# Graph layer with linear attention and experts: word conversions spread over a product's tiles, segment pairs prepared three places ahead and redistributed over the attention steps, the key-value group placed behind the key product, first weights loaded at once

## The chip, the cores and the metric

One core of a Trainium2 chip runs the whole program. The metric is the time on the device in microseconds, the median of several runs. PE is TensorE, PEld its weight loads, DVE is VectorE, ACT is ScalarE, POOL is GpSimd and SP is SyncE, which here only issues DMAs.

## The reference, cut to what matters

```python
xn = layernorm(x)                                   # x: 2500 x 512
h_self = xn @ W_self.T + b_self
H_all = einsum('rod,nd->rno', W_rel, xn) + b_rel    # 16 relations
agg = segment_sum(H_all[rel, tails], heads) + segment_sum(H_all[rel + 8, heads], tails)   # 20000 edges
gnn = relu(h_self + agg)
u = layernorm(xn) * gamma + beta                    # linear attention on u
q, k, v = elu(q) + 1, elu(k) + 1, v                 # from u @ qkv_w.T + qkv_b, 8 heads
out = (q @ (k.T @ v)) / (q @ sum(k))                # then @ out_w.T + out_b + xn
x = x + gnn + attention
x = x + experts(layernorm(x))                       # top 2 of 8, with modulation
```

In the kernel the edge list has 42,500 entries (forward, backward, loops), sorted by target tile; each `pair` is two columns of 128 edges whose rows are gathered and summed into one tile of targets by one-hot products.

## The kernel before, in words

The rows of x lie in 20 tiles of 128. fp32 products are made of three passes: every operand is split into a high part (fp32r, made on ACT, `hi_...`) and a low part (the rest, made on DVE, `lo_...`). A product of one tile is 12 matmuls of 512 columns: four blocks of the inner dimension by high-high, high-low and low-high (`three`, L772).

**The start.** SP loads x in four groups of five tiles and the words (128x512 blocks of a weight; four make one weight) of product 0. DVE takes the statistics of a group (`group_stats`), POOL the power, ACT normalises the tiles (`norm`), PE transposes them (`x_tr`), ACT and DVE split the transposed tile (`x_lo` on DVE). Only two words are loaded ahead; the other two wait until DVE has made a low part.

**The products.** Seventeen products q (16 relations, and the self product as q = 8) run over the 20 tiles. DVE evicts every tile (`evict`, L1169) into one of four buffers of HS; SP stores it (L394). PE may be four tiles ahead of the evictions (`h_ev`). During q, the four words of product q+1 are loaded into the two places of Wraw and split; before, the splits stand on ACT at tiles 2, 7, 12, 17 and on DVE behind the evictions of tiles 3, 8, 13, 18 (L1170). PE starts a product when its four low words are there (L819). While products 1 to 4 run, DVE also sorts the edges, four operations of sorting per tile (`take(ops, 4)`). From product 9 on, 176 of the 372 pairs are interleaved with the products.

**The steps.** Then 44 steps of the attention, with 8 slots each, and the other 196 pairs. Step `it` has on PE: slot 0, the key-value group (`m_kv`, L856), two small products of the modulation (L862, steps 3 to 18) and the transposes of the next u tile (L868); slot 1, the key product in steps 2 to 21 (query product from step 22), with a bias matmul ahead of it (L830); slot 3, the value product, or the transposes of q (L894); slot 4, from step 25, the output product; slot 7, transposes and the q x (k.T v) group (L914). The last output product stands behind the steps. Pairs stand at slots 1, 3, 5, 7, 0, 4, in this order of filling.

A pair goes through four engines. POOL gathers two times 128 rows (`indirect_dma_start`, L567) into a ring of seven places; ACT copies the high part (`hi_pair`, L612); DVE writes the one-hot (L1175) and the low part (L1178), together `st_pre`; PE does four matmuls (`pair`, L799); DVE adds the bank to `acc` (`st_add`, L1184). There are two banks: pair n waits for the addition of pair n-2. ACT and DVE prepare the pair that PE takes two slots later; on DVE the addition of pair n-2 stands directly ahead of the preparation of pair n. Every engine works through its list in order.

u goes round a loop from step to step: `z_part` (ACT, slot 2), transposes (PE), `xm_part` (ACT, slot 5), its low part (`m_lo`, DVE, slot 6, behind the pair prepared in that slot), then the key or query product of a later step.

```python
def pair_of_step(it, s):
    if not 0 <= it < PSTEPS:
        return None
    a, b = ((NP - SA) * t // PSTEPS for t in (it, it + 1))
    places = sorted((1, 3, 5, 7, 0, 4)[:b - a])
    return SA + a + places.index(s) if s in places else None

def pair_after(it, s):
    return pair_of_step(it + (s + 2) // 8, (s + 2) % 8)
```

Of the kernel before, what the change touches and what calls it, by code (L numbers as in the profile page):

```python
# [13 lines left out]
P = 128  # L14
# [17 lines left out]
PSTEPS = 41  # L32
NX = 8
NI = 16
NSL = (2 * NPAD - NX) // P + NX
EPS = 1e-5
# [33 lines left out]

def cuts(st):

    return st % 2 if st < SA else (st - SA) % 4
# [23 lines left out]

def pair_of_step(it, s):

    if not 0 <= it < PSTEPS:  # L100
        return None
    a, b = ((NP - SA) * t // PSTEPS for t in (it, it + 1))
    places = sorted((1, 3, 5, 7, 0, 4)[:b - a])
    return SA + a + places.index(s) if s in places else None


def pair_after(it, s):

    return pair_of_step(it + (s + 2) // 8, (s + 2) % 8)


FIRST = [pair_of_step(0, s) for s in range(2) if pair_of_step(0, s) is not None]
# [9 lines left out]
def build(nc, x, src, dst, et, w_all, b_all, gam_col, bet_col, insT, gate, rmod, gamw, betw, out,  # L122
          hh_d, ht_d, xn_d, tab_d):
    with ExitStack() as ctx:
# [175 lines left out]
        def zmix(i):  # L300
            places = [xb[:, j, :] for j in (12, 13, 14, 15, 21)] + [UM[:, j, :] for j in (0, 1, 2, 3, 8, 9, 10, 11)] + \
                [Wraw[:, 0, :], Wraw[:, 1, :]] + [xb[:, j, :] for j in (24, 25, 26, 27, 20)]
# [32 lines left out]

        def load_w(sp, q, k):
            wait(sp, "w_lo", KC * q + k - 1)
            sp.dma_start(Wraw[:, k % 2, :], wsrc[KC * ORDER[q] + k]).then_inc(S(f"w_raw{k % 2}"), 16)

        def hi_w(act, q, k):  # L340
            act.wait_ge(S(f"w_raw{k % 2}"), 16 * (2 * q + k // 2 + 1))
            act.activation(hi_of(q, k), Wraw[:, k % 2, :], ACT.Copy).then_inc(S("w_hi"), 1)  # L342

        def lo_w(dve, q, k):
            dve.wait_ge(S("w_hi"), KC * q + k + 1)
            dve.tensor_tensor(lo_of(q, k), Wraw[:, k % 2, :], hi_of(q, k).bitcast(F32), ALU.subtract).then_inc(S("w_lo"), 1)  # L346
# [7 lines left out]
        def _(sp):  # L354
            def load_group(g):
                a, b = 5 * g, min(5 * g + 5, NT - 1)
# [6 lines left out]
            load_group(1)  # L363
            load_b(sp, ORDER[0], 0)
            for j, v in enumerate((src, dst, et)):
                sp.dma_start(eI[:, j, 0:ECOL], v[0:ECOL * P].rearrange("(p c) -> p c", p=P)).then_inc(S("e_in"), 16)
            for k in range(2, KC):
                load_w(sp, 0, k)
            for g in (2, 3):
                load_group(g)  # L370
            sp.wait_ge(S("x_pad"), 1)
            sp.dma_start(acc[0:N - (NT - 1) * P, (NT - 1) * D:NT * D], x[(NT - 1) * P:N, :]).then_inc(S("x_in3"), 16)
# [6 lines left out]
            for q in range(NQ):  # L379
                for i in range(NT):  # L380
# [8 lines left out]
                    if i == 9:  # L389
# [5 lines left out]
                    if q == 0 and i % 5 == 4:  # L395
                        g = i // 5
                        sp.wait_ge(S("xn_ok"), g + 1)
# [19 lines left out]
            def step(it, A=None, L=None, B=None, C=None, Q=None, U=None, O=None, V=None, Y=None):  # L417
# [3 lines left out]
                if it == 0:  # L421
                    for k in range(2):
                        load_w(sp, QV, k)
                    sp.wait_ge(S("h_ev"), NT * NQ)
                    load_b(sp, WV, 0)
                    for k in range(2, KC):
                        load_w(sp, QV, k)
                    for h in range(HB):
# [1152 lines left out]
```

## Time and profile before

| | |
|---|---|
| median of 3 runs | 2203.46 us (2200.48 to 2204.74) |
| the profiled execution's own time | 2207.67 us |
| its span, first to last instruction | 2205.8 us |
| busy: PE, PEld, DVE, ACT, POOL | 2009.3 (91%), 1556.4 (71%), 1776.4 (81%), 733.7 (33%), 1357.0 (62%) us |
| mean granted clock of PE | 0.960 of full speed |
| the chain that ended last | PE 68%, DVE 17%, DMA 4%, POOL 4%, issue 4%, ACT 2% |

The products take from about 19 to 1263 us, the steps from 1263 to 1897 us, and the experts the rest. A granted clock of 1.00 is 2.4 GHz, 0.50 is 1.2 GHz. A row's count is that of the records, and its length that of one instruction or of a merged run of them; matmuls overlap, so that the distance between starts, not the length of one, is what a matmul costs.

### The profile page before, as it was taken

What the parts mean: (1) busy time and instruction counts of PE and PEld (TensorE: products, weight loads), DVE (VectorE), ACT (ScalarE), POOL (GpSimd) and SP (SyncE); (2) the same over time, 40 slices, a digit from 0 to 9 for tenths busy, and PEclk for the clock granted to TensorE, in tenths of its full rate; (3) what the DMA queues carried; (4) which work ended last, traced back from release to release, by engine and by line L of the source; (5) the groups of instructions that cost most, each with busy time, mean ns of one, the idle gap of its engine ahead of it and who ended that gap; (6) DMA issues with size and microseconds to landing.
All of it is one profiled execution on the core that took longest, in us unless ns stands there. A gap on an engine that the chain in (4) does not pass through costs nothing.

```text
span 2205.8 us, 29291 instructions
## 1 busy us (share of the span) xinstructions
PE 2009.3 (91%) x9264; PEld 1556.4 (71%) x9264; DVE 1776.4 (81%) x3579; ACT 733.7 (33%) x1027; POOL 1357.0 (62%) x1205
## 2 busy tenths in 40 slices
PE   5999899999999999999999968988879998648997
PEld 4878777777778888788888746666657777536882
DVE  5698988898888888788888878777889999785447
ACT  3200000000003333333333356566667776451110
POOL 1006777777717777777777778777787776005650
PEclk9999999999999999999999989999999999868995
DMA  5523222222117777787778787776666667344548
GB/s 209 183 106 120 97 100 92 87 73 92 54 43 239 248 241 231 239 245 240 234 250 243 225 233 241 230 215 211 185 207 213 207 214 176 113 155 134 163 146 291
DMA packets 175632, 398.51 MB, mean 181 GB/s; under 512 B 35752, under 2 KB 36136, under 8 KB 175480
## 3 DMA queue, kind: packets, MB, share of 16 engines
q0 software_dynamic: 77776, 220.47, 35.1%
q1 hardware_dynamic: 97704, 176.16, 22.5%
q8 instruction: 77, 1.26, 0.2%
q14 instruction: 75, 0.61, 0.1%
HBM read 283.99 MB, written 112.53 MB: 180 GB/s over the span
## 4 chain that ended last, share of the span: by engine, by line
PE 68%; DVE 17%; DMA 4%; POOL 4%; issue 4%; ACT 2%; DVEq 1%; SPq 0%; ACTq 0%; POOLq 0%
PE ps L774 16%; PE ps L776 16%; PE ps L775 16%; PE ps L804 6%; PE ps L805 5%; PE ps L796 4%; POOL G L567 2%; DVE Gr L1178 2%; POOL xb L567 2%; DVE HS L1169 2%; PE ps L862 1%; DVE G L1101 1%; DVE xTl L1178 1%; DMA G<-h_heads,tbl 1%; PE ps L989 1%
## 5 line engine op out<-in xcount | busy, mean ns | idle before, releaser
L774 PE MATMUL ps<-Wh,xTh 128*128 128x512 f32 x1600 | 643.9, 402 | 16.9 <-DVE Wl L346 10.4
L775 PE MATMUL ps<-Wl,xTh 128*128 128x512 f32 x1600 | 630.0, 394 | 0.0
L776 PE MATMUL ps<-Wh,xTl 128*128 128x512 f32 x1600 | 629.8, 394 | 0.0
L567 POOL DMA_INDIRECT G<-h_heads,tbl x366 | 457.7, 1251 | 212.9 <-issue 119.1
L542 POOL DMA_INDIRECT table_scratch<-msg x333 | 331.4, 995 | 220.9 <-DVE msg L1108 119.6
L612 ACT ACTIVATE spp<-G 128x1024 fp32r<-128x1024 f32 x232 | 245.4, 1059 | 430.8 <-PE ps L805 223.4
L774 PEld LDWEIGHTS ps<-Wh,xTh 128*128 128x128 f32 x1600 | 303.7, 190 | 86.6 <-DVE Wl L346 11.2
L776 PEld LDWEIGHTS ps<-Wh,xTl 128*128 128x128 f32 x1600 | 303.2, 189 | 65.7
L775 PEld LDWEIGHTS ps<-Wl,xTh 128*128 128x128 f32 x1600 | 303.6, 190 | 62.8
L1169 DVE TENSOR_TENSOR HS<-ps,brd 128x512 f32<-128x512 f32 x320 | 220.6, 689 | 157.2 <-PE ps L776 146.8
L1184 DVE TENSOR_TENSOR acc<-ps,acc 128x512 f32 x372 | 255.0, 686 | 69.9 <-PE ps L805 60.6
L567 POOL DMA_INDIRECT G<-h_tails,tbl x210 | 256.1, 1219 | 68.6 <-issue 57.6
L1178 DVE TENSOR_TENSOR Gr<-G,spp 128x1024 fp32r<-128x1024 f32 x232 | 283.1, 1220 | 13.7 <-ACT spp L612 13.3
L804 PE MATMUL ps<-spp,ohr 128*128 128x512 f32 x548 | 226.0, 412 | 38.6 <-DVE Gr L1178 26.3
L342 ACT ACTIVATE Wh<-Wraw 128x512 fp32r<-128x512 f32 x80 | 49.8, 624 | 564.1 <-DMA Wraw<-in_w_all 444.7
L567 POOL DMA_INDIRECT xb<-h_tails,tbl x162 | 194.1, 1198 | 52.3 <-issue 45.0
L805 PE MATMUL ps<-Gr,ohr 128*128 128x512 f32 x464 | 183.7, 396 | 0.0
L804 PEld LDWEIGHTS ps<-spp,ohr 128*128 128x128 f32 x548 | 103.8, 190 | 76.9 <-DVE Gr L1178 37.0
L796 PE MATMUL ps<-G 128*128 128x372 f16 x666 | 121.1, 322 | 0.1
L1175 DVE TENSOR_TENSOR ohr<-iotaf,tbl 128x256 fp32r<-128x256 f32 x274 | 116.2, 424 | 0.0
L1122 DVE TENSOR_SCALAR G<-G 128x128 f16<-128x128 f16 x333 | 112.6, 338 | 0.0
L804 PE MATMUL ps<-xTh,xTl 128*128 128x512 f32 x196 | 83.8, 428 | 28.3 <-DVE Gr L1178 18.7
(291 smaller groups left out, 2927.4 us busy)
## 6 DMA issues: line engine op xcount, KB each, us to landing
h_heads<-HS SPq DMA_DIRECT2D x160, 256.0 KB, 2.0
h_tails<-HS SPq DMA_DIRECT2D x160, 256.0 KB, 3.7
Wraw<-in_w_all SPq DMA_DIRECT2D x84, 256.0 KB, 4.0
xb<-xn_scratch SPq DMA_DIRECT2D x60, 256.0 KB, 4.3
G<-h_heads SPq DMA_DIRECT2D x40, 256.0 KB, 4.5
xb<-in_betw SPq DMA_DIRECT2D x32, 256.0 KB, 4.5
G<-h_heads,tbl POOLq DMA_INDIRECT x366, 4.6
table_scratch<-msg POOLq DMA_INDIRECT x333
```

Of the source, the lines that this page charges most:

```text
L542: pool.indirect_dma_start(out=tab_d, out_offset=bass.IndirectOffsetOnAxis(ap=adr[:, c:c + 1], axis=0), in_=pay[:, c, :], in_offset=None).t ...
L567: pool.indirect_dma_start(out=raw(st)[:, j, :], out_offset=None, in_=hh_d if st < SH else ht_d, in_offset=bass.IndirectOffsetOnAxis(ap=tbl ...
L612: act.activation(high(st), raw(st), ACT.Copy).then_inc(S("st_hi"), 1)
L774: a = pe.matmul(ps, lh(k), rh(k), start=first and k == 0, stop=False)
L775: a = pe.matmul(ps, lh(k), rl(k), start=False, stop=False)
L776: a = pe.matmul(ps, ll(k), rh(k), start=False, stop=k == KC - 1)
L796: a = pe.matmul(psb[5 + j][:, 0:TH], so_p[:, c % SO, j, :], so_t[:, c % SO, :], start=c == 0, stop=c == EC - 1)
L804: pe.matmul(ps, hot(st)[:, j, :], high(st)[:, j, :], start=j == 0, stop=False)
L805: a = pe.matmul(ps, hot(st)[:, j, :], low(st)[:, j, :], start=False, stop=j == 1)
L1169: dve.tensor_tensor(to, psb[i % HB][:], brd[:, q % 2, :], ALU.add).then_inc(S("h_ev"), 1)
L1178: dve.tensor_tensor(low(st), raw(st), high(st).bitcast(F32), ALU.subtract).then_inc(S("st_lo"), 1)
L1184: dve.tensor_tensor(acc[:, bass.ds(col, D)], pair_bank(st)[:], acc[:, bass.ds(col, D)], ALU.add).then_inc(S("st_ad"), 1)
```

## The change

1. **Start.** x is loaded in five groups, of 2, 3, 5, 5 and 5 tiles; all four words of product 0 are loaded at once, two of them into places of HS that are not yet in use. ACT normalises single tiles, three ahead of the transposes, and the transposes wait for their tile alone.
2. **Words.** The words of the next product are split at tiles 1, 5, 9, 13 (ACT) and 2, 6, 10, 14 (DVE); in product 0 at tiles 6, 9, 12, 15 and 7, 10, 13, 16. The fourth word is loaded at tile 8 in place of 9.
3. **Pairs.** 43 steps hold pairs in place of 41, in shares: steps 0 to 3 hold 2, 2, 3 and 4, steps 4 to 21 hold 5 or 6 (101 in all), steps 22 and 23 three each, steps 24 to 42 hold four, once five (78). They are prepared three places ahead: on DVE the addition of pair n-3 stands ahead of the preparation of pair n.
4. **Order in a key-value step.** The key-value group, the modulation's products (now steps 6 to 21) and the transposes move from slot 0 to slot 2, behind the key product; from step 22 on the transposes are at slot 0 as before.
5. **Value weight and biases.** The value words are split one by one in slots of steps 0 and 1 and no longer all ahead of step 0. Of the bias rows only the key's is loaded and made at step 1; the others are loaded at step 8 and made in steps 16 and 17. The query words move to steps 10 to 14, the modulation's loads to steps 4 to 19. The output words are loaded at steps 19, 20, 23, 24 (before: 19 to 22) and split in steps 22, 22, 24, 25.
6. Two of the places that hold the attention's results move to `brd`, and the wait for all pairs stands at result 17 instead of 15.

```diff
-PSTEPS = 41
+PSTEPS = 43
+LEAD = 3
+XG = ((0, 2), (2, 5), (5, 10), (10, 15), (15, 20))
+def words_at(q):
+    return (6, 9, 12, 15) if q == 0 else (1, 5, 9, 13)
+def pairs_before(it):
+    share = [4, 4, 6, 8] + [11] * 18 + [6, 6] + [8] * (PSTEPS - 24)
+    return SA + (NP - SA) * sum(share[:it]) // sum(share)
 def pair_of_step(it, s):
-    a, b = ((NP - SA) * t // PSTEPS for t in (it, it + 1))
+    a, b = pairs_before(it), pairs_before(it + 1)
     places = sorted((1, 3, 5, 7, 0, 4)[:b - a])
-    return SA + a + places.index(s) if s in places else None
+    return a + places.index(s) if s in places else None
 def pair_after(it, s):
-    return pair_of_step(it + (s + 2) // 8, (s + 2) % 8)
+    return pair_of_step(it + (s + LEAD) // 8, (s + LEAD) % 8)
...
+        def raw_w(q, k):
+            return HS[:, k, :] if q == 0 and k >= 2 else Wraw[:, k % 2, :]
         def load_w(sp, q, k):
-            wait(sp, "w_lo", KC * q + k - 1)
-            sp.dma_start(Wraw[:, k % 2, :], wsrc[KC * ORDER[q] + k]).then_inc(S(f"w_raw{k % 2}"), 16)
+            if q:
+                wait(sp, "w_lo", KC * q + k - 1)
+            sp.dma_start(raw_w(q, k), wsrc[KC * ORDER[q] + k]).then_inc(S(f"w_raw{k if q == 0 else k % 2}"), 16)
...
                     if i == 4:
                         load_w(sp, q + 1, 2)
-                    if i == 9:
+                    if i == 8:
                         load_w(sp, q + 1, 3)
...
+                if it == 1:
                     sp.wait_ge(S("h_ev"), NT * NQ)
+                    for h in range(HB):
+                        sp.wait_ge(S(f"h_out{h}"), 16 * NREL * NT // HB)
+                    sp.dma_start(HS[:, 0, :], b_all[WK:WK + 1, :].to_broadcast([P, D])).then_inc(S("b_rows"), 16)
...
+                if 10 <= it < 14:
+                    load_w(sp, QQ, it - 10)
+                if it in (19, 20, 23, 24):
+                    load_w(sp, QO, (19, 20, 23, 24).index(it))
...
-                if 19 <= it < 23:
-                    load_w(sp, QO, it - 19)
...
-                        if i in (0, 4, 9):
-                            norm((0, 4, 9).index(i) + 1)
+                        for n in ((), (2, 3, 4))[i] if i < 2 else range(i + 3, min(i + 4, NT)):
+                            norm(n)
...
-                    if i % 5 == 2:
+                    if i in words_at(q):
                         wait(act, "h_pe", NT * q)
-                        hi_w(act, q + 1, i // 5)
+                        hi_w(act, q + 1, words_at(q).index(i))
...
-                if it == 0:
-                    for k in range(KC):
-                        hi_w(act, QV, k)
...
+                    if s in (4, 6) and it < 2:
+                        hi_w(act, QV, 2 * it + s // 2 - 2)
...
-                    if s == 0 and C is not None:
+                    if s == 2 and C is not None:
...
-                    if s == 0 and 3 <= it <= 18:
+                    if s == 2 and 6 <= it <= 21:
...
-                    if s == 0 and A is not None:
+                    if s == (2 if it < 22 else 0) and A is not None:
...
...
-                        if i in (1, 6):
-                            group_stats(2 + i // 5)
-                        if i in (3, 8):
+                        if i in (2, 6, 11):
                             nb0(2 + i // 5)
                         if i + 1 < NT:
                             x_lo(i + 1)
+                        if i == 0:
+                            nb0(1)
+                        if i in (1, 5, 10):
+                            group_stats(2 + i // 5)
...
-                if i % 5 == 3:
-                    lo_w(dve, q + 1, i // 5)
+                if i - 1 in words_at(q):
+                    lo_w(dve, q + 1, words_at(q).index(i - 1))
...
                     if st is not None:
-                        if st >= SA + 2:
-                            st_add(st - 2)
+                        if st >= SA + LEAD:
+                            st_add(st - LEAD)
                         st_pre(st)
+                    if s in (5, 7) and it < 2:
+                        lo_w(dve, QV, 2 * it + s // 2 - 2)
...
-                    if s == 6 and 1 <= it < 4:
-                        bias_row(it - 1)
+                    if s == 6 and it in (1, 16, 17):
+                        bias_row(max(it - 15, 0))
```

## Rows read from the trace of the kernel before

**Rows 1.** Busy time by stretch: us, then PE, PEld, DVE, ACT, POOL, clock, DMA, GB/s
```profile
88.00:300.00 212.00, 201.63 (x870) 166.01 (x869) 180.89 (x363) 9.55 (x16) 99.30 (x94) 0.96 0.36 120
1260.00:1315.00 55.00, 33.03 (x119) 21.06 (x119) 41.13 (x73) 25.52 (x36) 37.89 (x32) 0.81 0.82 237
1315.00:1600.00 285.00, 256.75 (x1143) 187.88 (x1142) 226.41 (x328) 179.52 (x270) 222.06 (x183) 1.00 0.71 216
1640.00:1875.00 235.00, 214.14 (x1066) 172.03 (x1066) 223.75 (x351) 166.91 (x259) 177.18 (x150) 0.99 0.70 202
```

**Rows 2.** Timeline of the first 52 us: start, us, engine, line, count, idle before
```profile
6.81 3.06 DVE L1035 BATCH_NORM_STATS2 stn<-acc 128x6 f32<-128x512 f32 x5 [6.81 <-DMA acc<-in_x]
...
12.45 3.63 ACT L600 ACTIVATE acc<-acc,nb,rs 128x512 f32<-128x512 f32 x5 [3.63 <-DVE nb L1049]
...
18.87 0.79 PE L774 MATMUL ps<-Wh,xTh 128*128 128x512 f32 x1 [0.71 <-DVE xTl L1053]
...
28.86 0.80 PE L774 MATMUL ps<-Wh,xTh 128*128 128x512 f32 x1 [4.41 <-DVE xTl L1053]
...
51.96 0.50 PE L774 MATMUL ps<-Wh,xTh 128*128 128x512 f32 x1 [1.40 <-DVE xTl L1053]
```

**Rows 3.** Timeline, PE and DVE, where products 2 and 4 begin
```profile
151.55 0.80 PE L774 MATMUL ps<-Wh,xTh 128*128 128x512 f32 x1 [3.80 <-DVE Wl L346]
...
265.65 0.69 DVE L1169 TENSOR_TENSOR HS<-ps,brd 128x512 f32<-128x512 f32 x1
...
268.70 0.69 DVE L1169 TENSOR_TENSOR HS<-ps,brd 128x512 f32<-128x512 f32 x1
269.31 0.68 DVE L346 TENSOR_TENSOR Wl<-Wraw,Wh 128x512 fp32r<-128x512 f32 x1
...
270.05 0.79 PE L774 MATMUL ps<-Wh,xTh 128*128 128x512 f32 x1 [6.58 <-DVE Wl L346]
```

**Rows 4.** Timeline, ACT and PE, up to the first key product
```profile
1276.36 0.63 ACT L342 ACTIVATE Wh<-Wraw 128x512 fp32r<-128x512 f32 x1 [4.75 <-DMA Wraw<-in_w_all]
...
1282.28 0.80 PE L804 MATMUL ps<-spp,ohr 128*128 128x512 f32 x1 [11.50 <-DVE Gr L1178]
...
1304.59 0.47 PE L830 MATMUL ps<-HSr,xTl 128*128 128x512 f32 x1 [1.88 <-DVE xTl L1343]
```

**Rows 5.** Timeline, DVE and PE, in the key and value steps
```profile
1312.46 0.69 DVE L1184 TENSOR_TENSOR acc<-ps,acc 128x512 f32 x1 [1.47 <-PE ps L805]
...
1313.40 1.22 DVE L1178 TENSOR_TENSOR xTl<-xb,spp 128x1024 fp32r<-128x1024 f32 x1
...
1314.68 0.50 PE L804 MATMUL ps<-spp,ohr 128*128 128x512 f32 x1 [1.42 <-DVE xTl L1178]
...
1316.70 1.88 PE L862 MATMUL ps<-xb 128*8 128x512 f32 x4
1318.51 0.66 PE L868 MATMUL ps<-ident,xb 128*128 128x128 f32 x4
...
1501.40 0.39 PE L830 MATMUL ps<-HSr,xTl 128*128 128x512 f32 x1
...
1516.75 0.40 PE L830 MATMUL ps<-HSr,xTl 128*128 128x512 f32 x1
```

**Rows 6.** Line 567: count, ns min/median/max, first and last start
```profile
L567 POOL DMA_INDIRECT G<-h_tails,tbl x210: 952/1127/2420, 1291.9 to 1851.6; - x105
```

**Rows 7.** Timeline, PE, in step 22
```profile
1613.35 0.80 PE L804 MATMUL ps<-xTh,xTl 128*128 128x512 f32 x1 [7.19 <-DVE Gr L1178]
```

**Rows 8.** Timeline, PE: steps 22, 25, 40 and the last output product
```profile
1600.43 0.47 PE L830 MATMUL ps<-HSr,xTl 128*128 128x512 f32 x1
...
1647.52 0.39 PE L830 MATMUL ps<-HSr,xTl 128*128 128x512 f32 x1
...
1859.63 0.40 PE L830 MATMUL ps<-HSr,xTl 128*128 128x512 f32 x1
...
1893.98 0.50 PE L830 MATMUL ps<-HSr,xTl 128*128 128x512 f32 x1 [1.41 <-DVE xTl L1276]
```

More of the change, by code:

```diff
@@ L595, in _, with norm @@
             ch = Chain(act, "act_ch")
-            def norm(g):
-                act.wait_ge(S("nb0"), g + 1)
-                for i in range(5 * g, 5 * g + 5):
-                    a = act.activation(at(i), at(i), ACT.Identity, bias=nb[:, i:i + 1], scale=rs[:, i:i + 1])
-                a.then_inc(S("xn_ok"), 1)
+            def norm(i):
+                act.wait_ge(S("nb0"), 1 + sum(i >= a for a, _ in XG[1:]))
+                act.activation(at(i), at(i), ACT.Identity, bias=nb[:, i:i + 1], scale=rs[:, i:i + 1]).then_inc(S("xn_ok"), 1)
             def hi_pair(st):
@@ L616, in _ @@
             norm(0)
+            norm(1)
             hi_w(act, 0, 2)
@@ L698, in step @@
                         xm_part(A)
+                    if s == 5 and it == 24:
+                        hi_w(act, QO, 2)
                     if s == 6 and V is not None:
@@ L883, in step @@
                         proj(psb[2][:], 0, QQ, "m_k", bias=1)
+                    if s == 2 and C is not None:
+                        pe.wait_ge(S("m_k3"), C + 1)
+                        pe.wait_ge(S("m_v"), C + 1)
+                        for k in range(KC):
+                            c = slice(k * P, (k + 1) * P)
+                            a = pe.matmul(pkv[:, k, 0:P + 2], kt[:, c], vx[:, k, :], start=False, stop=False, skip_group_check=True)
+                        a.then_inc(S("m_kv"), 1)
+                    if s == 2 and 6 <= it <= 21:
+                        for c in range(2 * (it - 6), 2 * (it - 5)):
+                            e, k = c // KC, c % KC
+                            pe.wait_ge(S(f"bw_in{c % 4}"), 16 * (c // 4 + 1))
+                            pe.matmul(psb[7][0:NX, :], ibr[:, e, k, :], bw[:, c % 4, :],
+                                      start=False, stop=False, skip_group_check=True).then_inc(S("bw_used"), 1)
+                    if s == (2 if it < 22 else 0) and A is not None:
+                        pe.wait_ge(S("m_z"), A + 1)
+                        wait(pe, "m_hi", A)
+                        for k in range(KC):
+                            a = pe.transpose(psb[4][:, k * P:(k + 1) * P], zz[:, k * P:(k + 1) * P], ident[:])
+                        a.then_inc(S("m_tr"), 1)
                     if s == 3 and B is not None:
@@ L1308, in step @@
             def step(it, A=None, L=None, B=None, C=None, Q=None, U=None, O=None, V=None, Y=None):
-                if it == 0:
-                    for k in range(KC):
-                        lo_w(dve, QV, k)
                 for s in range(8):
```

129 lines of the change are left out of this document (57 added, 72 removed).

## The prediction, made before the change was run

> **What bounds the kernel now.** I read the page's slices and chain first (PE 91% busy, 68% of the chain), then the busy time by stretch, then the waits of PE in each stretch, then the timelines around the longest waits. In the products PE is full but for a few holes. In the steps it is not, and no one engine is: in the key-value steps 28 of 285 us of PE are idle while DVE has 226 of 285 and POOL 222 plus its gaps; in the query-output steps DVE has 224 of 235 [rows 1]. POOL leaves 0.30 us between gathers, so 150 gathers in the last stretch cost (177.2/150 + 0.30) x 2 = 2.96 us a pair, and about 3.0 us in the stretch before it [rows 1]. A gather takes anything from 0.95 to 2.4 us [rows 6]. So a step has three lanes of almost one length, and the order in which they wait for one another decides.
>
> **The start.** DVE begins when five tiles have landed (6.81); from the end of the statistics (9.87) to normalising (12.45) it is 2.6 us, and the first product stands at 18.87 behind five normalised tiles and two late words [rows 2]. With two tiles: landed at about 4.5 (bounds 2.7, two fifths of 6.81, and 6.81), statistics 2 x 0.61, then 2.6, two tiles of 0.73, two words on ACT and DVE (1.9), the split tile (1.2): 12.0 to 12.9, I take 12. Gain 6.8. The wait of 4.41 at tile 1 goes; a group of five statistics (3.06 and 0.6) now stands ahead of the split of tile 3, behind the normalising of tile 5 on ACT, and costs 2.2: gain 2.2. The product at 28.86 ran at 1.2 GHz (0.80 us for its first matmul against 0.50 at 51.96) [rows 2]; that is 12 matmuls at 0.43 in place of 0.23, gain 2.4. Against it: in product 0 SP now stands at tile 4 for a word place that DVE frees only at tile 7. Behind it wait the stores of tiles 4 to 7 and the 1,280 KB of normalised rows, and DVE's evictions 8 and 9 wait for these stores (four buffers). With the statistics of tile 10 behind that, tiles 7 and 12 wait 1.2 and 3.4 us where before tile 7 waited 1.40 [rows 2]: loss 3.2. Sum of the start: 8 us gained (range 3 to 12, depending on the landing and on the stores).
>
> **The words.** Sorting makes a tile 3.05 us long on DVE (265.65 to 268.70) [rows 3] against 12 x 0.23 = 2.76 on PE, so DVE falls behind, and the last word, tied to the eviction of tile 18, comes at 151 and 269.31: PE waits 3.80 and 6.58 us and then runs its first 12 matmuls or so at half clock (0.80 and 0.79 us) [rows 3], 2.3 and 2.7 us more. Bound to tile 14 the word comes 12 us earlier and both waits go: 15.4 us. But DVE stays behind; without the pause PE meets its bound of four tiles ahead of the evictions. DVE's own list then sets the pace until the sorting of the half ends: laid out from these rows, the eviction that frees the ninth tile of product 2 comes at 170.0 where PE would be at 169.7, and in product 4 the same happens at 279.0 against 277.1. I take 6.0 + 7.3 = 13 us (range 10 to 15.4). From product 9 on, one tile earlier for the first word costs nothing: ACT waits there for gathers anyway, and DVE's preparation has 1 us of slack; if that cover is gone it is 1 us for each of 8 products.
>
> **The beginning of the steps.** All four value words, two of them late (ACT waited 4.75), hold DVE and ACT, and PE stands 11.50 us; the first key product comes at 1304.59 [rows 4] with ten pairs done. Afterwards only four pairs, one bias row and no words are ahead of it. What is late next is the second u tile, whose load SP issues only after `z_part`, and the words loaded behind the key's bias: I get 1287 (between 1282 and 1293). 17.6 us earlier, but with six pairs fewer.
>
> **A key-value step.** Before, with five pairs: 15.35 us (1501.40 to 1516.75) [rows 5]. My reckoning for it: on DVE an addition is 0.60, a preparation 1.46 (1312.46 to 1313.40 is the addition and the one-hot, the low part is 1.13 more); from a pair's start to its addition 1.2 us; from the low part's start to the pair 1.28 [rows 5]; on PE a matmul is 0.23 (201.63/870) [rows 1], so a pair 0.91, key 3.08 (13 and a start), value 2.72; pair and group together 2.02, so the group 1.0, and modulation 1.81 (1316.70 to 1318.51) [rows 5]; transposes 0.4, four quarters of a matmul and their starts. From the start of the value product: first pair at 2.7, its addition 3.9, the preparation of the fourth 4.85, that pair at 6.1 (1.6 us of waiting; 1.42 in the row), then group, modulation, transposes, pair, key, pair: 15.2. So the layout explains the row. Those 3.2 us of group, modulation and transposes stand where DVE prepares the next step's pair and the u tile; they are its cover.
>
> Afterwards this work stands between key and value product, where DVE has little left to do. From the start of the value product, six pairs: pair 3 at 2.72, DVE idle until its addition at 3.92; then DVE has, in one line, three additions, three preparations, `kt`, and the last preparation with addition and the low part of u behind it (0.60 + 1.46 + 0.60 + 1.46 + 0.60 + 0.60 + 1.46 + 0.60): 11.3, and the key product starts at 11.4. PE's own work in this time is 2.72 + 5 x 0.91 = 7.3. Key, pair, group, modulation, transposes: 7.2 more. The step is 18.65 us; with five pairs the same line gives 16.85. That the preparation is three places ahead does not help, because the addition of pair n-3 stands ahead of it. Steps 4 to 21 hold 101 pairs. Step 2 is 15.3 (low clock at its key product), 3 is 14.2, 4 and 5 without modulation 15.0 and 16.8; steps 6 to 21, ten of 18.65 and six of 16.85, are 287.6, and two bias rows ahead of the low part of u 4.7. Step 22 begins at 1287 + 61.3 + 292.3 = 1640.6, 40 us later than the 1600.43 of before [rows 8], with 112 pairs done and not 105.
>
> **Steps 22 to 43.** In step 22 SP had stood behind an output word, the next u tile came late, and PE waited 7.19 us [rows 7] and ran slow after it; with the words at steps 23 and 24 this goes. Step 22 with three pairs, the end of the group and two words is 11.8 on DVE, 23 is 10, 24 is 11.5, 25 is 13. Then four pairs a step in place of 4.8. Before: (1859.63 - 1647.52)/15 = 14.14 us a step [rows 8], which is 4.8 x 2.96, POOL's pace. Now POOL needs 12.1, DVE 4 x 2.1 and 3.6 for the rest 12.0, PE 11.7; three lanes at one length lose some, I take 12.4 (bounds 12.1 and the 14.14 of before): 16 x 12.4 = 198.4. Step 42 starts at 1885, the last output product 17 us later at 1902, against 1893.98 [rows 8]. Steps together: 8 us lost.
>
> **The sum.** -8 - 13 + 8 = -13 us on the profiled execution's 2207.67 (span 2205.8, 1.9 us around it). The median of the runs is 4.2 us below that execution: 2203.5 - 13 = 2190. About 0.2%, 4.4 us, is what a measurement of this kernel can tell from no change.
>
> **Rivals.** (a) *The gathers pace the key-value steps.* If DVE is not held as I have laid out, POOL is: 5.6 x 3.0 = 16.8 us a step in place of 17.95, 18 steps, 21 us less: 2169. For it: with its gaps POOL was taken for 222.1 + 183 x 0.30 = 277 of 285 us before [rows 1]. Against it: the line of DVE work is in order, and its layout met the row of before to 1%. The Trainium skill, page SBUF — State Buffer, section Who interferes with whom, has DVE and GpSimd exclude each other at a shared port pair for a whole instruction when DVE is in a two-port mode. The spread from 0.95 to 2.4 us agrees in kind [rows 6]; if every gather took the least of it, a pair would be 2.5 us and POOL's step 14.1, so that by the page the pace of rival (a) exists only through that exclusion. (b) *Slower: the query-output steps keep their length.* DVE was 95% busy there [rows 1], and three preparations ahead put a pair's work in front of `o_lo`, for which the transposes of q wait. If they stay at 14.14 us, 16 x 1.7 = 28 us more: 2218. It decides from 13.2 us a step (0.8 x 16 = 13) on. Against it: 14.14 is POOL's pace for 4.8 pairs, and `o_lo` comes 0.3 us late by my layout. (c) *The start does not come out.* Stores and splits of product 0 take back what the early tiles bring, and the sorting bound takes more: 12 us less gain, 2202, no change.
>
> **Chances.** The forecast 0.48 (own range 2178 to 2202), (a) 0.26, (b) 0.15, (c) 0.11. Faster: nine tenths of the forecast, all of (a), a third of (c): 0.73. Slower: (b) and a little of the others: 0.17. Same: 0.10. The range must reach (a) with its own spread and (c), and leaves out most of (b): 2163 to 2208.
>
> **What would show it.** The first product at about 12 us; no PE wait at the start of products 2 and 4, and short ones some tiles later; the first key product near 1304.6 - 21 - 17.6 = 1266; key products 18.7 and 16.9 us apart in steps 6 to 21, with three PE waits of 1 to 2 us in each, ahead of the pairs 7 and 0 and of the key product, all released by DVE, and DVE near 75% busy; query products 12.4 apart from step 26; no 7 us wait in step 22. I am wrong if key products are 17 us apart or less, with ACT waiting for gathers; if query products are over 13.2 apart; or if PE in product 0 waits longer than 6 us in all after its first matmul.

## The result: slower by 1.2%, and the profile after

The changed kernel takes 2232.1 us (median of four runs, 2227.4 to 2232.8) against 2204.1 us for the kernel before in runs on the same chip. The ratio is 1.0124, with an interval of 1.011 to 1.0137. The forecast was 2190 us, with a range up to 2208: wrong, and on the wrong side. The profiled execution spans 2230.4 us against 2205.8.

The busy time by stretch comes first again (columns as in [rows 1], same stretches). Line numbers of after are higher: the three products are L801 to L803 (before L774 to L776), the pairs L830 and L831 (L804, L805), the key, query and output products' first matmul L856 (L830), the addition of a pair L1208 (L1184), one-hot and low part L1199 and L1202, the low part of a u or x tile L1371 and L1077.

```profile
88.00:300.00 212.00, 210.09 (x926) 169.47 (x925) 191.12 (x407) 10.00 (x16) 102.36 (x97) 1.00 0.37 125
1260.00:1315.00 55.00, 38.44 (x146) 29.28 (x147) 33.38 (x49) 25.92 (x41) 29.89 (x29) 0.78 0.68 182
1315.00:1600.00 285.00, 234.84 (x916) 161.22 (x916) 201.62 (x292) 151.14 (x223) 200.77 (x165) 0.92 0.66 199
1640.00:1875.00 235.00, 220.71 (x1116) 178.87 (x1116) 221.37 (x356) 174.93 (x280) 160.88 (x153) 0.99 0.70 209
```

Products 1 to 4 are full now (PE 210.09 of 212 us, before 201.63). In the last row PE is busy for 220.71 us in place of 214.14, though the first 14 us of that stretch still belong to the key-value steps of the changed kernel. The loss stands in the third row: in the key-value steps every engine is busy for less time than before, PE 22 us less, DVE 25 us and POOL 21 us less, and the granted clock is 0.92 where it was 1.00. That looks like engines waiting for one another, and not like one engine with too much to do; the runs below test it.

Where the time went, by marks that both traces have (the last eviction of the products on DVE, the first key product, the first query product, the last output product):

| stretch | before, us | after, us | difference | forecast |
|---|---|---|---|---|
| start to the last eviction | 1261.8 | 1247.4 | -14.4 | -21 |
| from there to the first key product | 42.8 | 27.3 | -15.5 | -17.6 |
| the 20 key-value steps | 295.8 | 379.3 | +83.5 | +57.8 |
| query-output steps, to the last output product | 293.6 | 265.1 | -28.5 | -32.2 |
| sum | | | +25.1 | -13 |

The table compares the two profiled executions. All four signs are right; the loss in the key-value steps is larger than forecast by 25.7 us, and the three gains together are 12.4 us smaller.

One key-value step of six pairs in the timeline of after, PE and DVE (start, us, engine, line, tiles, count, idle before and its releaser); it answers to [rows 5]:

```profile
1386.71 0.47 PE L801 MATMUL ps<-Wh,xTh 128*128 128x512 f32 x1
...
1390.77 0.69 DVE L1208 TENSOR_TENSOR acc<-ps,acc 128x512 f32 x1 [4.81 <-PE ps L831]
...
1392.84 0.69 DVE L1208 TENSOR_TENSOR acc<-ps,acc 128x512 f32 x1
...
1393.67 0.47 PE L830 MATMUL ps<-xTh,xTl 128*128 128x512 f32 x1 [0.90 <-DVE acc L1208]
...
1394.91 0.69 DVE L1361 SCALAR_TENSOR_TENSOR xb<-xb 128x512 f32<-128x512 f32 x1
1395.51 0.69 DVE L1208 TENSOR_TENSOR acc<-ps,acc 128x512 f32 x1
...
1396.34 0.47 PE L830 MATMUL ps<-xTh,xTl 128*128 128x512 f32 x1 [1.51 <-DVE acc L1208]
...
1397.64 0.68 DVE L1371 TENSOR_TENSOR xTl<-xb,xTh 128x512 fp32r<-128x512 f32 x1
...
1398.38 0.49 PE L856 MATMUL ps<-HSr,xTl 128*128 128x512 f32 x1 [0.87 <-DVE xTl L1371]
...
1400.28 0.63 PE L802 MATMUL ps<-Wl,xTh 128*128 128x512 f32 x1
...
1400.71 0.63 PE L803 MATMUL ps<-Wh,xTl 128*128 128x512 f32 x1
```

The value product starts at 1386.71. DVE sits idle for 4.81 us, because everything it still has to do hangs on the first pair behind that product, and then works in one line up to the low part of u at 1397.64. The key product follows 11.67 us after the value product; the layout had said 11.4. PE waits 0.90, 1.51 and 0.87 us on the way. What the layout did not have is the last two rows: their starts are 0.43 us apart, not 0.23. Behind the three waits the granted clock is down at 1.2 GHz from 1399.0 to about 1402, and the 13 matmuls of the key product take 4.67 us where they take 3.08 at full clock:

```profile
1398.40:1402.30 3.90, 3.90 (x10) 3.07 (x11) 3.90 (x6) 0.00 (x0) 2.99 (x4) 0.56 0.66 190
1402.30:1405.00 2.70, 2.70 (x17) 2.23 (x17) 0.94 (x3) 0.00 (x0) 2.09 (x3) 1.00 0.49 156
```

(The same columns as above; the clock is the third figure from the right, 0.56 and then 1.00.) Of the 16 key products of steps 6 to 21, eleven start at such a clock (0.50 to 0.70 in their first 3.2 us), and all four of steps 2 to 5 (0.50 to 0.57). The same waits don't always lead to it: ahead of the key products at 1323.32 and at 1417.16 PE waits 0.42, 1.50 and about 0.86 us both times, and the one runs at half clock and the other not:

```profile
1417.10:1420.50 3.40, 3.34 (x15) 2.76 (x16) 3.40 (x7) 0.99 (x1) 2.49 (x4) 1.00 0.68 196
1323.30:1326.60 3.30, 3.28 (x9) 2.56 (x10) 3.30 (x6) 1.06 (x1) 2.39 (x4) 0.57 0.69 202
```

The start, timeline of PE and DVE of after, for [rows 2]:

```profile
12.31 0.80 PE L801 MATMUL ps<-Wh,xTh 128*128 128x512 f32 x1 [1.54 <-DVE xTl L1077]
...
26.42 0.58 PE L801 MATMUL ps<-Wh,xTh 128*128 128x512 f32 x1 [2.31 <-DVE xTl L1077]
...
49.67 0.69 DVE L1193 TENSOR_TENSOR HS<-ps,brd 128x512 f32<-128x512 f32 x1 [1.99 <-DMA h_heads<-HS]
...
53.74 0.69 DVE L1193 TENSOR_TENSOR HS<-ps,brd 128x512 f32<-128x512 f32 x1 [1.83 <-DMA h_heads<-HS]
...
61.57 0.79 PE L801 MATMUL ps<-Wh,xTh 128*128 128x512 f32 x1 [3.02 <-DVE xTl L1077]
```

The first product comes at 12.31, and the wait of 2.31 us at tile 3 is there. Two evictions wait 1.99 and 1.83 us for stores, and PE then waits 3.02 us and goes on at half clock (0.79 us for its first matmul). Half clock follows the shorter wait too, as the stretches behind the two waits show (columns as above, the clock third from the right):

```profile
26.40:31.20 4.80, 4.78 (x16) 3.83 (x17) 1.31 (x3) 1.13 (x2) 0.00 (x0) 0.64 0.16 62
61.50:67.50 6.00, 5.93 (x16) 4.66 (x17) 3.46 (x12) 1.97 (x4) 0.00 (x0) 0.50 0.93 333
```

### The profile page after: what moved, and what is told of

It is laid out like the page before. It is cut to its first block, busy times and chain, and to the rows that moved or that the text cites. A ratio compares the mean times of both kernels' runs of the same rounds, so it can differ in the third digit from the quotient of the medians.

```text
span 2230.4 us, 29310 instructions
## 1 busy us (share of the span) xinstructions
PE 2040.5 (91%) x9264; PEld 1567.4 (70%) x9264; DVE 1772.5 (79%) x3581; ACT 729.9 (33%) x1027; POOL 1336.4 (60%) x1206
## 4 chain that ended last, share of the span: by engine, by line
PE 69%; DVE 20%; issue 4%; DMA 2%; ACT 2%; DVEq 1%; POOL 1%; SPq 0%; ACTq 0%; POOLq 0%
PE ps L801 16%; PE ps L802 16%; PE ps L803 16%; PE ps L830 6%; PE ps L831 6%; PE ps L822 4%; DVE HS L1193 2%; DVE Gr L1202 2%; DVE acc L1208 1%; DVE G L1125 1%; PE ps L902 1%; DVE xTl L1202 1%; DVEq L1205 1%; PE ps L856 1%; PE ps L1015 1%
## 5 line engine op out<-in xcount | busy, mean ns | idle before, releaser
L801 PE MATMUL ps<-Wh,xTh 128*128 128x512 f32 x1600 | 653.7, 409 | 8.5 <-DVE xTl L1077 7.9
L802 PE MATMUL ps<-Wl,xTh 128*128 128x512 f32 x1600 | 636.8, 398 | 0.0
L803 PE MATMUL ps<-Wh,xTl 128*128 128x512 f32 x1600 | 635.9, 397 | 0.0
L801 PEld LDWEIGHTS ps<-Wh,xTh 128*128 128x128 f32 x1600 | 308.2, 193 | 81.7 <-DVE xTl L1077 9.2
L803 PEld LDWEIGHTS ps<-Wh,xTl 128*128 128x128 f32 x1600 | 307.5, 192 | 68.4
L1208 DVE TENSOR_TENSOR acc<-ps,acc 128x512 f32 x372 | 254.8, 685 | 86.8 <-PE ps L831 77.0
L592 POOL DMA_INDIRECT G<-h_tails,tbl x210 | 238.1, 1134 | 109.3 <-PE ps L831 55.7
L1202 DVE TENSOR_TENSOR Gr<-G,spp 128x1024 fp32r<-128x1024 f32 x232 | 282.9, 1219 | 15.8 <-ACT spp L635 15.8
L830 PE MATMUL ps<-spp,ohr 128*128 128x512 f32 x548 | 224.5, 410 | 27.3 <-DVE acc L1208 25.6
L592 POOL DMA_INDIRECT xb<-h_tails,tbl x162 | 188.7, 1165 | 90.2 <-PE ps L831 49.0
L831 PE MATMUL ps<-Gr,ohr 128*128 128x512 f32 x464 | 184.1, 397 | 0.0
L830 PEld LDWEIGHTS ps<-spp,ohr 128*128 128x128 f32 x548 | 103.8, 189 | 66.7 <-issue 29.5
L1199 DVE TENSOR_TENSOR ohr<-iotaf,tbl 128x256 fp32r<-128x256 f32 x274 | 117.0, 427 | 0.0
L830 PE MATMUL ps<-xTh,xTl 128*128 128x512 f32 x196 | 80.6, 411 | 33.2 <-DVE acc L1208 32.9
```

The lines of the kernel that those rows point to most:

```text
L592: pool.indirect_dma_start(out=raw(st)[:, j, :], out_offset=None, in_=hh_d if st < SH else ht_d, in_offset=bass.IndirectOffsetOnAxis(ap=tbl ...
L801: a = pe.matmul(ps, lh(k), rh(k), start=first and k == 0, stop=False)
L802: a = pe.matmul(ps, lh(k), rl(k), start=False, stop=False)
L803: a = pe.matmul(ps, ll(k), rh(k), start=False, stop=k == KC - 1)
L830: pe.matmul(ps, hot(st)[:, j, :], high(st)[:, j, :], start=j == 0, stop=False)
L831: a = pe.matmul(ps, hot(st)[:, j, :], low(st)[:, j, :], start=False, stop=j == 1)
```

## The experiments

Theory 1 was that the new place of the K V group, the modulation and the transposes takes away the work that PE did while DVE prepared the next pair and the u tile, and that DVE's line then sets the step. Its rivals: six pairs are too many whatever the order, the gathers set the pace, or the clock is the cost and not the line. Each run is given with its ratio to the kernel before, measured beside it; the median of that kernel was 2202.5 to 2206.3 us in the different groups of runs, so that a few us between two runs of different groups say nothing by themselves.

| run | us | ratio | interval |
|---|---|---|---|
| changed kernel | 2232.1 | 1.0124 | 1.011 to 1.0137 |
| 1 start and words only | 2192.3 | 0.9941 | 0.9917 to 0.9964 |
| 2 changed, group in front | 2177.7 | 0.9875 | 0.9852 to 0.9898 |
| 3 changed, twelve fillers | 2312.8 | 1.0488 | 1.0464 to 1.0512 |
| 4 changed, low part of u first | 2228.1 | 1.0100 | 1.0075 to 1.0125 |
| 5 changed, three fillers | 2215.8 | 1.0058 | 1.0042 to 1.0075 |
| 6 changed, even share | 2235.9 | 1.0145 | 1.0128 to 1.0162 |
| 7 as 2, two places ahead | 2183.2 | 0.9914 | 0.9898 to 0.9931 |
| 8 before, new order only | 2251.4 | 1.0224 | 1.0207 to 1.0241 |
| 9 as 2, word loads later | 2179.5 | 0.9881 | 0.9864 to 0.9897 |
| 10 as 9, feature map first | 2181.3 | 0.9883 | 0.9866 to 0.9900 |
| 11 as 10, five pairs | 2171.6 | 0.9847 | 0.9828 to 0.9866 |
| 12 as 9, five pairs | 2167.1 | 0.9839 | 0.9822 to 0.9856 |

**Run 1: start and words alone.** The kernel before with the change's parts for groups of statistics, first weights and places of the words; the steps' code is that of before.

> The kernel before with two parts of the change alone: the early groups of statistics with all first weights loaded at once, and the words of the products spread over tiles 1, 5, 9 and 13 (6, 9, 12 and 15 in product 0). The 44 steps are those of before. My account: both parts bring what I forecast for them, 8 + 13 = 21 us, and the steps keep their length: 2183 us (2178 to 2188), the first key product near 1284. Rival: the relation products end 21 us earlier but the steps, paced by DVE and the gathers, give it back: 2195 or more.

2192.3 us, a gain of 12 us. The last eviction comes at 1248.7 (13.1 us earlier than before) and the first key product at 1293.1. The steps keep their lengths: 15.3 us for most key-value steps. So almost nothing is given back in the steps; the start and the words bring about 13 us and not 21, and the expectation of 2178 to 2188 is missed by the part of the forecast that did not come.

**Run 2: the group in front.** Only PE's order changes:

```diff
-                    if s == 2 and C is not None:
+                    if s == 0 and C is not None:
...
-                    if s == 2 and 6 <= it <= 21:
+                    if s == 0 and 6 <= it <= 21:
...
-                    if s == (2 if it < 22 else 0) and A is not None:
+                    if s == 0 and A is not None:
```

(and the block stands ahead of the key product, as before the change)

> The changed kernel, with the K V group, the modulation's products and the u transposes put back ahead of the key product on PE (slot 0, as before the change); pairs, lead, words and biases as changed. Theory 1 (that work was the cover for DVE's line ahead of the key product): the 20 key-value steps fall from 18.96 us to the pace of the gathers, 16.8 to 17.2, so 35 to 43 us less, 2189 to 2197, and key products run at full clock. Theory 2 (six pairs are too much for DVE and POOL in any order): steps of 18.5 us or more, 2223 to 2235.

2177.7 us, 54 us below the changed kernel with the same pairs, lead, words and biases. In its profiled execution (2186.2 us, the slowest of the four) the 20 key-value steps take 328.6 us in place of 379.3, 50.7 less where 35 to 43 were expected: steps 6 to 21 bring 43.4 of it, and steps 2 to 5 another 7.3. From step 4 on all key products run at full clock. Busy time of the key-value stretch in this kernel and in the changed one, 1330 to 1600:

```profile
1330.00:1600.00 270.00, 239.67 (x1010) 166.06 (x1011) 218.07 (x312) 163.31 (x238) 215.77 (x179) 0.99 0.73 224
```

```profile
1330.00:1600.00 270.00, 222.63 (x869) 152.10 (x868) 190.03 (x276) 142.17 (x209) 190.50 (x156) 0.92 0.66 198
```

With the group in front the clock is 0.99, and POOL does 179 gathers and not 156. Its own waits there, 1330 to 1590, for this kernel (columns: engine, tile, line, what it waited for, us, times, longest):

```profile
POOL G L592 <- issue: 27.4, 90, 0.3
POOL xb L592 <- issue: 21.3, 70, 0.3
POOL G L592 <- PE ps L831: 2.1, 7, 0.3
```

and for the changed kernel:

```profile
POOL G L592 <- PE ps L831: 22.3, 10, 4.7
POOL G L592 <- issue: 22.2, 73, 0.3
```

In the changed kernel POOL stands and waits for PE to use up a pair. With the group in front it has no pause but its own 0.3 us per gather, and (215.77/179 + 0.30) x 2 = 3.01 us a pair makes 16.9 us for the 5.6 pairs of a step: steps 6 to 21 take 16.8 us in the mean. Rival (a) of the forecast thus describes this kernel, and is false for the one it was made for.

What makes a gather long can be read in the same trace. Two gathers, and the operation of DVE beside which the second one begins:

```profile
1402.58 0.95 POOL L592 DMA_INDIRECT xb<-h_tails,tbl  x1 [0.30 <-issue]
...
1405.03 1.21 DVE L1202 TENSOR_TENSOR xTl<-xb,xTh 128x1024 fp32r<-128x1024 f32 x1
1405.30 1.76 POOL L592 DMA_INDIRECT G<-h_tails,tbl  x1 [0.30 <-issue]
```

The gather at 1405.30 begins while DVE makes a pair's low part (L1202), which ends at 1406.24, and ends itself 0.83 us after that. Between 1330 and 1600 this holds with few exceptions: the 85 gathers that began during such a low part took 1.47 us in the mean, which is what was left of it and 0.83 us more, and the other 93 took 0.98; the low part took 1.21 to 1.25 us in any case. Had the 85 taken 0.957 us, the median of the others, they would have been 43.6 us shorter in all. DVE's work thus lengthens the gathers that pace this kernel.

**Runs 3 and 5: fillers in PE's waits.** Ahead of pair 7, of pair 0 and of the key product, in steps 6 to 21, PE multiplies zeros into a bank of the K V sums, which leaves the sums as they are:

```diff
+                    if 6 <= it < 22:
+                        for _ in range({7: 1, 0: 1, 1: 1}.get(s, 0)):
+                            pe.matmul(psb[5][:], on[:, 0:P], on, start=False, stop=False, skip_group_check=True)
```

Run 3 had 3, 6 and 3 in place of 1, 1 and 1.

> The changed kernel with twelve matmuls of 512 columns of zeros added in each of steps 6 to 21, into a bank of the K V sums: three where PE waits ahead of pair 7, six ahead of pair 0, three ahead of the key product (0.23 us each, 2.8 us in a step whose three waits are 3.3 us). Nothing waits less for DVE. If the granted clock that falls after these waits costs 1.85 us of a step, the step falls by that: 16 steps, 25 to 30 us less, about 2204. If DVE's line sets the step whatever PE's clock is, the time stays at 2230 to 2236.

2312.8 us: it tested nothing, as the filler was sized wrongly. `on` is plain f32 and not fp32r, and the trace has two records of 0.45 us for each such matmul, so that twelve are 10.8 us of work in a step. PE was full (268.7 of 270 us) at clock 1.00 and steps were 24 to 25.2 us long. What it did show is that PE at work keeps its clock here.

> The changed kernel again with products of zeros where PE waits in steps 6 to 21, but one in each of the three places and not three, six and three: the run before showed that each of them is four passes of 0.23 us, about 0.9 us, so that three fill the waits (0.90, 1.51, 0.87 us) nearly. If half clock after the waits costs 1.85 us in a step of six pairs, key products run at full clock and the 16 steps lose 20 to 30 us: 2202 to 2212. If the clock is on no path, 2230 to 2236.

2215.8 us, 16 us below the changed kernel, though PE does 2.7 us more work a step. The trace of run 5, the stretch in question and one key product's (its clock third from the right):

```profile
1330.00:1600.00 270.00, 254.90 (x1008) 165.72 (x1006) 197.78 (x287) 150.61 (x222) 201.83 (x163) 1.00 0.68 209
...
1413.90:1417.00 3.10, 3.10 (x14) 2.58 (x15) 3.10 (x6) 1.06 (x1) 2.29 (x3) 1.00 0.63 190
```

Key products are now 18.9 and 17.2 us apart (eight of the former and five of the latter among steps 6 to 21): the 18.65 and 16.85 that the forecast had, 0.3 us longer. Steps 6 to 21 take 294.8 us in place of 312.1, 17.3 us less, about 1.6 for each of the eleven slow key products, and that is the whole gain. So 17.3 us of the changed kernel's loss are half clock in these steps. The trace has two records of 0.45 us for each filler where the expectation speaks of four passes of 0.23; both are 0.9 us, and the records don't tell how many passes lie in them.

**Run 4: the low part of u first.** On DVE, at slot 6, the low part of u stands ahead of the pair's addition and preparation.

```diff
                 for s in range(8):
+                    if s == 6 and A is not None:
+                        dve.wait_ge(S("m_hi"), A + 1)
+                        dve.tensor_tensor(mxl(0), xmf, mxh(0).bitcast(F32), ALU.subtract).then_inc(S("m_lo"), 1)
                     st = pair_after(it, s)
```

> The changed kernel with one move on DVE: at slot 6 the low part of the next u tile, for which the key product waits, comes ahead of the addition and preparation of the pair behind the key product. Theory 1 (DVE's serial line ahead of the key product sets the step): the key product starts 2.06 us earlier in each step, the pair behind it is still ready in time, 30 to 40 us less, 2192 to 2202. Theory 2 (total work of DVE or POOL sets the step): the wait moves to another pair and the time stays within 5 us of 2232.

2228.1 us: no gain beyond 4 us, so this form of theory 1 missed. The timeline of PE says why:

```profile
1396.12 0.47 PE L830 MATMUL ps<-xTh,xTl 128*128 128x512 f32 x1 [0.90 <-DVE acc L1208]
1399.39 0.47 PE L830 MATMUL ps<-xTh,xTl 128*128 128x512 f32 x1 [2.11 <-DVE acc L1208]
1400.81 0.63 PE L856 MATMUL ps<-HSr,xTl 128*128 128x512 f32 x1
```

The wait ahead of the key product (0.87) is gone, and pair 0, which stands ahead of it on PE, waits 2.11 us in place of 1.51. It waits for an addition (L1208), not for its own low part. In that execution (2236.2 us, the slowest of the four) the key-value steps are 10 us shorter than in the changed kernel and the query-output part 10 us longer. There are two banks for pairs, so pair n needs the addition of pair n-2; with three places ahead that addition stands on DVE behind the preparation of pair n, and the low part of u had now been put in front of it too. The line is DVE's, but its last link ahead of the key product is this addition.

**Run 6: even share.** `pairs_before` is 196 pairs over 41 steps again.

> The changed kernel with the pairs spread evenly over 41 steps again (4.8 a step), all else as changed. The forecast's term for six pairs in a key-value step: these fall from 18.8 to about 17 us a step, 33 us less in all, and the query-output steps go from 12.1 back to about 14 us, 30 us more; the first steps have 2 to 3 pairs more each, 5 us. So 2225 to 2238: the share is no part of the loss. If six pairs are what makes the step long, and the query-output steps stay under 13 us, 2205 or less.

2235.9 us, as theory 1 had it. The 20 key-value steps take 342.8 us in place of 379.3 and the rest to the last output product 290.8 in place of 265.1, and the first key product comes 17 us later. The share moves time between stretches and changes the sum by 4 us. Here 12 of the 16 key products of steps 6 to 21 ran at full clock, most of them behind waits of 0.42, 1.50 and 0.86 us.

**Run 7: two places ahead** (`LEAD = 2`, on the kernel of run 2).

> The kernel with the group in front (2177.7 us), and pairs prepared two places ahead as before the change, not three. With three ahead the addition of pair n-2, whose bank pair n needs, stands on DVE behind the preparation of pair n; with two ahead it stands in front of it, and the low part of pair n follows it. Theory: DVE's line grows by one preparation behind an addition, but in this order the gathers pace the key-value steps, so the time stays within 6 us of 2178. Rival: three ahead is what lets DVE run without a wait: 2195 or more.

2183.2 us against 2177.7, within the 6 us expected; the two intervals just meet at 0.9898. The 20 key-value steps take 328.7 us here and 328.6 in run 2. What the lead of three is worth, if anything, is a few us and not shown.

**Run 8: the new order on the kernel before.** The edit of run 2 the other way round, and nothing else of the change.

> The kernel before with one part of the change alone: K V group, modulation and u transposes behind the key product on PE. Pairs two ahead and evenly spread, old start and words. If this order uncovers DVE's line also with 4.8 pairs a step: key-value steps of about 17 us in place of 14.8 to 15.3 and a clock below 1, 30 to 45 us more, 2234 to 2249. If only six pairs and three ahead make the line long: within 5 us of 2204.

2251.4 us, 49 us slower than before. The 20 key-value steps take 343.6 us in place of 295.8, most of them 17.1 to 17.3 us with five pairs, and 12 of the 16 key products of steps 6 to 21 ran at full clock (1.00). Those of steps 2 to 5 and the other four ran wholly or partly at half clock, and all 20 together took about 13 us more than before the edit. So of the 47.8 us about 13 are clock and 35 the line, by this estimate. The time is 2 us above the range expected. The preparation is two places ahead here, so the loss doesn't need the lead of three. So this one part costs 49 us on the kernel before (run 8) and 54 on the changed one (run 2 against it), and the rest of the change is a gain of about 26 us. No run moved the group, the modulation's products or the transposes alone, so which of the three counts for how much is open.

**Run 9: word loads later in product 0**, on the kernel of run 2.

```diff
-                    if i == 4:
+                    if i == (4 if q else 8):
                         load_w(sp, q + 1, 2)
-                    if i == 8:
+                    if i == (8 if q else 11):
                         load_w(sp, q + 1, 3)
```

> The kernel with the group in front (2177.7 us), and in product 0 SP issues the loads of the last two words at tiles 8 and 11, not 4 and 8. It then doesn't stand at tile 4 until DVE has freed a word place at tile 7, and the stores behind it leave in time. If these late stores are what took the missing part of the start's gain: no wait of DVE's evictions for stores, the wait of 3.02 us at tile 12 shorter than 1 us, product 0 ends at 83 to 86 us in place of 89.4, and the time is 3 to 6 us lower. If DVE's statistics alone hold tile 12, it waits as before and the time stays.

DVE's waits from 30 to 90 us in the changed kernel:

```profile
DVE HS L1193 <- PE ps L803: 15.0, 10, 3.5
DVE HS L1193 <- DMA h_heads<-HS: 3.8, 2, 2.0
```

and in run 9:

```profile
DVE HS L1193 <- PE ps L803: 15.4, 12, 3.5
DVE xTl L1077 <- ACT xTh L647: 3.0, 8, 0.4
```

The waits for stores are gone and product 0 ends at 85.0 us in place of 89.4 (89.1 in run 2). PE's wait at tile 12 is 1.50 us (under 1 us was expected, so DVE's own work holds that tile as well), and its next matmul takes 0.50 us, full clock. The products end 6.8 us earlier than in run 2, 4.7 earlier than in the changed kernel. In the medians this does not show (2179.5 against 2177.7): executions of these kernels differ by up to 10 us, so in whole time the gain stays unproved.

**Runs 10 to 12: towards a better kernel.** Run 10 puts the feature map `kt` ahead of slot 5's addition and preparation; run 11 adds `[9] * 18` for `[11] * 18` in the share; run 12 has that share without the move of `kt`.

> As the run before, and on DVE the key's feature map (kt) ahead of the addition and preparation of slot 5, since in the order with the group in front PE waits for kt before the group (18.2 us of 270). If DVE's order still sets PE's pace: 10 us less than the run before. If the gathers pace these steps (POOL has no pause there but its 0.3 us between gathers, ACT waits 98 us of 270 for gathered rows), the wait moves and the time is the same within 3 us.

> As the run before, with 5 pairs in most key-value steps in place of 5.6 (share 9 in place of 11) and more in the query-output steps. If the gathers pace the key-value steps: 9 pairs fewer there at 2.93 us are 26 us less until PE's own work of about 14.5 us bounds them (so 16.4 to about 15 us a step, 25 us), and 9 pairs more in the query-output steps at DVE's 2.06 us are 19 us more: 2 to 8 us less. If both kinds of step are bound by DVE: no change.

> The last run (group in front, loads of words at tiles 8 and 11, 5 pairs in most key-value steps) with kt back behind the addition and preparation of slot 5. With kt ahead the wait of PE moved to pair 0 and to the key product and the granted clock in the steps was 0.96; with kt behind it stood ahead of the group and the clock was 0.99. Theory: five pairs are what brought the gain, and kt ahead costs what it brings: 2165 to 2173, K V steps of 15 us at full clock. Rival: kt ahead is needed once the gathers no longer pace the steps: 2177 or more.

Run 10 is 2181.3 us: no change, and ahead of the group PE now waits for ACT. Run 11 is 2171.6 and run 12 is 2167.1, which is 1.6% below the kernel before and 2.9% below the changed one by the medians, the best of all. In run 12 most key-value steps are 15.0 us long (298.6 for the 20, 329.6 in run 9, from which it differs by the share alone) and the query-output part takes 285.1 (264.6 in run 9). The term for the query-output steps in the expectation is met (20.5 us more, 19 expected), that for the key-value steps is more than met (31.0 us less, 25 expected). POOL again has no pause but its 0.3 us, and five pairs at 2 x (183.99/152 + 0.30) = 3.02 us are 15.1: the gathers still pace these steps.

## Why the prediction was wrong, by its own steps

**The start** (8 us gained). 3.5 us came. The first product at 12 us was right (12.31), the wait of 2.2 at tile 3 too (2.31), and the stores held behind SP's word load were found where they were said to be, at 1.99 and 1.83 us; run 9 shows that they do it. Mis-sized was the clock, twice. Behind the wait at tile 3 the product ran at 0.64 of full clock and took 1.6 us more (4.79 us to the next tile against 3.20), where the term had counted 2.4 us gained for a product no longer slow. The wait at tile 12 was 3.02 us against 3.4 said, but half clock follows it for 2.8 us (5.99 against 3.20), and the term had only the wait. These two are 4.4 of the 4.5 us missing. Run 9, with neither the stores' waits nor the slow matmuls at tile 12, has product 0 end 4.4 us earlier than the changed kernel; its product at tile 3 is still slow.

**The words** (13 us). Both waits went and sorting then bounded DVE, as said. From the end of product 0 to the end of product 4, the gain grew from 3.5 to 14.8 us: 11.3, inside the range of 10 to 15.4. The relation products, costed at nothing, took 0.4 us back in the changed kernel (2.0 in run 1).

**The beginning of the steps** (17.6). 15.5: the first key product still waited 3.66 us and then ran at half clock.

**The key-value steps.** Here the mechanism was right in its parts and the size decisive. DVE's line, the three waits of 0.9 to 1.5 us and their places, the 11.4 us to the key product and the two step lengths at full clock (run 5) are as laid out. The failing step is "Key, pair, group, modulation, transposes: 7.2 more": it prices the key product at 0.23 us a matmul right behind three waits. Eleven of 16 ran wholly or partly at 1.2 GHz, which is 17.3 us over steps 6 to 21 (the changed kernel against run 5). The forecast had counted this very cost in the kernel before, at the start and at the words, and for step 2 of the changed one, and not here. Steps 2 to 5 were 67.2 us and not 61.3: gaps of 0.42, 1.50 and about 0.86 us stand ahead of the key products at 1306.50 and 1323.32 too, one of 3.41 us ahead of that at 1289.75, and all three run at half clock. They took 4.7 us more together than at full clock, which by estimate is most of the 5.9 us; no run filled these gaps. The remaining 2.5 us of the 25.7 are 0.15 us a step.

**Steps 22 to 43.** 265.1 us against 261.4; from step 26 on a step took 12.1 us against 12.4 said. Rival (b) was false.

**The rivals and the chances.** Rival (a) had 0.26 and its mechanism is not in this kernel: POOL waited for PE. It is the pace of the kernels with the group in front, and the prediction was right that this pace rests on DVE: in run 2's stretch of 270 us the gathers would be 43.6 us shorter in all without what they took beside L1202. The condition that the prediction names is another matter. L1202 is a TENSOR_TENSOR with two SBUF inputs; by the Trainium skill, page SBUF — State Buffer, section Who interferes with whom, `tensor_tensor` has no two-port mode, but a DVE instruction with two SBUF inputs contends with a GpSimd instruction that reads SBUF. The trace agrees, with 1.47 us for gathers that began during L1202 and 0.98 for the others. No rival held a further loss in the key-value steps: the only slower one was about the query-output steps. With 17.3 us for the clock and 5.9 for steps 2 to 5 the forecast's own sum would have been 2213, and with the three gains 12.4 us smaller, as measured, 2226, against 2232.1 measured. The rest is the 2.5 us above and about 4 us between the profiled executions and the medians.

The larger lesson is in the parts. The sum mixed a loss of about 50 us from one edit with gains of 26 us from all others and asked only for the sign of the total; run 8 is a kernel that could have been laid out by itself.

## What to carry to other kernels

Before work is moved on an engine that waits, ask what it covered: 3.2 us of group, modulation and transposes covered a preparation and a low part on DVE, and moving them cost 49 us over 20 steps although no engine had more to do. Several short waits close together need a clock term, as a long one does: price the matmuls behind them at the lower level as the bad case. Here that case came for 11 of 16 key products, and for 4 of 16 with the even share. With a lead of n places and m banks, see behind which preparation the addition stands that frees the bank: beyond m places the lead moves the wait and doesn't remove it. Run 4 shows such a wait (2.11 us for L1208); no run shows what the lead costs or brings in whole time. Where gathers set the pace, look at which operation of DVE they begin beside.

## What the runs showed of the hardware

No single wait in the step above was longer than 1.51 us, and the granted clock fell to 1.2 GHz behind them (0.56 in the mean from 1398.4 to 1402.3), though not after each such set of waits. A single wait of 2.31 us in product 0 was followed by half clock as well (0.64 from 26.4 to 31.2), one of 1.50 us in run 9 was not. With the same places filled by products whose results change nothing the clock stayed at 1.00, and a kernel with 2.7 us more of PE work in each of 16 steps was 16 us faster. A gather on POOL that began while DVE ran a TENSOR_TENSOR of 1024 columns with two SBUF inputs ended 0.83 us after it (run 2, 85 gathers, 1.47 us in the mean against 0.98), and DVE's instruction was no longer for it. A plain f32 matmul of 512 columns is two records of about 0.45 us, four times an fp32r one at 0.23 us.
